# Four chained layers: layer three starts inside layer two's last entry, and layer four splits x one entry earlier

**Profile.** How to read it: one execution, slowest core, us unless ns; L and a number is a source line. 1 busy time by engine, 2 the same in 40 slices (tenths; PEclk the granted TensorE clock), 3 DMA queues, 4 the chain that set the end, 5 groups by cost and what they waited for, 6 DMA issues and landing times. The chain is left out here.

```text
span 3739.4 us, 40628 instructions
## 1 busy us (share of the span) xinstructions
PE 3314.9 (89%) x13808; PEld 1992.9 (53%) x13808; DVE 2402.2 (64%) x2086; ACT 1403.4 (38%) x1487; POOL 1526.8 (41%) x798
## 2 busy tenths in 40 slices
PE   4999999999999999999999999999998795677776
PEld 2444444454454454454454457777776684455554
DVE  2766666667666666666666747777776515367666
ACT  1452552542542633633634532222222222244343
POOL 1563463462562652643643643333333002133435
PEclk7999999999999999999999999999999897798988
DMA  3433423423413514604505500000000202000000
GB/s 95 110 98 84 112 78 102 96 72 102 117 51 102 136 33 113 147 10 125 141 20 132 130 12 30 27 32 24 22 22 12 105 1 118 12 23 34 34 22 34
DMA packets 70373, 259.02 MB, mean 69 GB/s; under 512 B 12336, under 2 KB 16048, under 8 KB 62768
## 3 DMA queue, kind: packets, MB, share of 16 engines
q1 hardware_dynamic: 54192, 172.84, 14.5%
q0 software_dynamic: 16000, 83.89, 10.6%
HBM read 47.76 MB, written 33.55 MB: 22 GB/s over the span
## 5 line engine op out<-in xcount | busy, mean ns | idle before, releaser
L1234 DVE TENSOR_REDUCE l_mcol<-psum 128x1 f32<-128x1024 f32 x640 | 769.8, 1222 | 398.2 <-PE psum L889 395.2
L739 ACT ACTIVATE l_probs<-psum 128x1024 f32<-128x1024 f32 x640 | 631.2, 1024 | 554.0 <-PE psum L889 317.0
L889 PE MATMUL psum<-l_stack 96*128 96x512 f32 (+2 forms) x2304 | 744.1, 445 | 75.8 <-ACT l_probs L739 33.2
L625 POOL TENSOR_TENSOR l_sums<-l_sums,l_probs 128x1024 f32<-128x1024 f32 x256 | 655.8, 2562 | 116.3 <-ACT l_probs L739 104.8
L889 PEld LDWEIGHTS psum<-l_stack 96*128 96x128 f32 (+2 forms) x2304 | 400.2, 192 | 490.6 <-ACT l_probs L739 181.3
L1001 PE MATMUL psum<-l_probs,l_v 128*32 128x512 f32 x2048 | 270.9, 604 | 0.0
L1035 PE MATMUL psum<-l_stack 128*128 128x512 f32 x768 | 252.9, 437 | 0.0
L1044 PE MATMUL psum<-l_probs,l_v 128*128 128x512 f32 x512 | 241.9, 595 | 1.4 <-ACT l_probs L739 1.4
L2343 POOL TENSOR_TENSOR l_sum<-l_sum,l_probs 128x1024 f32<-128x1024 f32 x48 | 120.1, 2502 | 214.1 <-ACT l_probs_hi L2401 214.1
L625 POOL TENSOR_TENSOR l_sums<-l_probs 128x1024 f32<-128x1024 f32 x48 | 114.5, 2386 | 224.7 <-ACT l_probs L739 195.7
L1476 POOL TENSOR_TENSOR l_acc<-l_acc,l_probs 128x1024 f32<-128x1024 f32 x48 | 134.7, 2807 | 146.0 <-ACT l_probs L1537 146.0
(11 more groups left out here) (276 smaller groups left out, 6061.0 us busy)
## 6 DMA issues: line engine op xcount, KB each, us to landing
l_stack<-l_probs SPq DMA_DIRECT2D x384, 128.0 KB, 2.9
l_sums<-l_probs POOLq DMA_DIRECT2D x48, 1024.0 KB, 7.0
l_x<-x SPq DMA_DIRECT2D x32, 1024.0 KB, 4.9
l_sums<-l_probs POOLq DMA_DIRECT2D x48, 512.0 KB, 4.9
l_stack<-l_combined SPq DMA_DIRECT2D x16, 1024.0 KB, 6.6
l_stack<-l_qm_km SPq DMA_DIRECT2D x16, 1024.0 KB, 4.6
l_sums<-l_probs SPq DMA_DIRECT2D x8, 1024.0 KB, 4.5
l_combined<-x SPq DMA_DIRECT2D x8, 1024.0 KB, 6.0
```

Of the source, the lines that this page charges most:

```text
L625: pool.tensor_tensor(dst, dst if t > 1 else pr[:, tile_at[hd, 0] % RING], pr[:, tile_at[hd, t] % RING], ALU.add)\
L739: act.activation(pr[:, e % RING], slots.tile(f"s_{hd}_{t}")[:], ACT.Exp, scale=scale).then_inc(exped.sem, 1)
L889: mm = pe.matmul(out, l, r[:, h * HALF:(h + 1) * HALF], start=i == 0, stop=i == len(left) - 1)
L1234: dve.tensor_reduce(mcol[:, i, t:t + 1], slots.tile(job)[:], AX.X, ALU.max).then_inc(slots.free_sem(job), 1)
```

**Starting point.**

| what | us |
|---|---|
| measured time, median of three | 3734.07 |
| the profiled execution's own time | 3741.09 |
| its span | 3739.4 |
| TensorE matmul busy in the span | 3314.9 (89%) |
| VectorE busy | 2402.2 (64%) |
| ScalarE busy | 1403.4 (38%) |
| GpSimd busy | 1526.8 (41%) |
| TensorE busy from 2895 to 2928 us (33 us) | 5.22 |
| TensorE busy from 3150 to 3175 us (25 us) | 0.00 |
| TensorE busy from 3320 to 3390 us (70 us) | 56.37 |
| VectorE busy from 3320 to 3390 us (70 us) | 50.12 |

**Reference program.**

```python
x = _L0_conv_ref(x, ...)   # group norms, convolutions, 8-head attention, two wide heads, feed-forward

# second layer
h = group_norm(x) * gn_scale + gn_bias
q, k, v = wq @ h + bq, wk @ h + bk, wv @ h + bv
attn = softmax(einsum('bci,bcj->bij', q, k) * C ** -0.5)
x = x + wp @ einsum('bij,bcj->bci', attn, v) + bp

# third layer
xbar = x - mean(x, axis=2)
cov = matmul(xbar, xbar^T) / M
An = cov / trace(cov)
Y, Z = Newton-Schulz iterations on An        # products of 256x256 matrices
scale1 = sigmoid(w2 @ relu(w1 @ mean(x)))
scale2 = sigmoid(u2 @ relu(u1 @ mean_of_rows(sqrt(cov))))
z = (scale1 + scale2) * x
x = relu((z - bn_mean) * inv + bn_beta) + x

# fourth layer
q, k, v = Wq @ x + bq, Wk @ x + bk, Wv @ x + bv     # q, k of 32 rows
out = (v @ softmax(q^T k)^T) * gamma + x
```

**Change tried.** The third layer's Block is gone: its engines' programs follow the second's in the same one. The third layer's loads of samples 0 to 6, set-up, the statistics and centring of samples 0 and 1 and the batch norm's constants are called from the second layer's last entry; sample 7 is loaded once the second layer's last store has landed. Before it overwrites PSUM, TensorE waits for the second layer's reads of it. In the fourth layer the split of x is made for entry n + 2 near the end of entry n, the front's places move two or three ahead, and the maxima row moves from the entry's end to place 28. The loop holds two turns of two entries instead of three, and more entries stand outside it. In the hand-over from first to second layer the "k1" job moves ahead of the last waits.

```diff
@@ layer0, last entry
-            if not follows:
-                begin(act, "k1")      # now straight behind begin(act, "k0")
@@ tensor
+            else:
+                begin(pe, "k1")
             stat(n, 2, "stat_post")
             if follows:
                 front_job(n + 1, "v1")
             else:
-                begin(pe, "k1")
@@ layer1
+    begin_after = {1: "stats0", 3: "stats1", 5: "batch_norm", 7: "centre"}
...
+            else:
+                sp.wait_ge(v_full.sem, v_full.at(n, VPARTS))
+                sp.wait_ge(q_lo.sem, q_lo.at(n, CK))
+                sp.wait_ge(xb_ready.sem, xb_ready.at(n, CK))
+                begin(sp)
...
+                if not follows and t == STAT_AFTER - 1:
+                    begin(pool)
...
+                if not follows and t in begin_after:
+                    begin(dve, begin_after[t])
...
+    def den_drained(eng):
+        slots.wait_drained(eng, B - 1, "den")
+
+    def out_drained(eng):
+        eng.wait_ge(po_read.sem, po_read.at(B - 1, CK))
@@ layer2
+    def begin_sync(sp):
+        sp.wait_ge(before.sem, before.at(B - 2, 16))
+        load(sp, 0)
         sp.dma_start(wt[:], w2).then_inc(w_in.sem, 16)
         sp.dma_start(vec[:], v2).then_inc(w_in.sem, 16)
+        for u in range(1, B - 1):
+            load(sp, u)
+
+    def sync(sp):
+        sp.wait_ge(before.sem, before.at(B - 1, 16))
+        load(sp, B - 1)
...
         trace(1)
+        before_den(pe)
         for u in range(B):
...
+            if u + 2 == HALF_B:
+                before_out(pe)
...
+    def begin_vector(dve, part):
+        if part == "batch_norm":
+            batch_norm(dve)
+        elif part == "centre":
+            for u in range(2):
+                centre(dve, u)
+        else:
+            sample_stats(dve, int(part[-1]))
...
-        centre(0)
         norm(0)
-        centre(1)
         norm(1)
-        batch_norm()
@@ layer3
-    front = {3: "q", 6: "k", 9: "v0", 12: "v1"}
-    front |= {15 + 2 * t: f"max{t}" for t in range(NT)}
+    front = {1: "q", 4: "k", 7: "v0", 10: "v1"}
+    front |= {12 + 2 * t: f"max{t}" for t in range(NT)}
+    ROW_AT = 28
+    LEADING_AT = 27
@@ scalar, entry
             exp(n, 1)
-            if followed:
-                leading(n + 1, 1 - u, turn + u)
             for i in range(NT * QUARTERS):
...
+                if followed == 2 and i == LEADING_AT:
+                    leading(n + 2, u, turn + 1)
+
+            if followed:
+                maxima_row(n + 1, 1 - u)
             slots.wait_full(act, n, "den")
...
-            if followed:
-                maxima_row(n + 1, 1 - u)
@@ tensor, entry
-            if followed:
-                maxima_row(n + 1)
+                if followed and i == ROW_AT:
+                    maxima_row(n + 1)
@@ vector, entry
-                if followed and i == 0:
-                    x_rests(n + 1, 1 - u)
...
+                if followed == 2 and i in (LEADING_AT, LEADING_AT + 2):
+                    x_rest(n + 2, u, (i - LEADING_AT) // 2)
@@ vector, before the entries
-        x_rests(0, 0)
+        for c in range(CK):
+            x_rest(0, 0, c)
         for i in sorted(front):
             front_part(0, 0, front[i])
+            if front[i] == "v1":
+                for c in range(CK):
+                    x_rest(1, 1, c)
```

More of the change, by code:

```diff
@@ L160 @@
     begin_vector: object = None
+    drained: tuple = ()
 class Memory:
@@ L860, in entry @@
                 begin(act, "k0")
+                begin(act, "k1")
             act.wait_ge(gn[2][1].sem, gn[2][1].at(n, 4))
@@ L1429, in begin_sync, with sync @@
         sp.sem_inc(stored.sem, 16)
-    def sync(sp):
+    def sync(sp, begin):
         def entry(n, follows):
@@ L1445, in sync @@
         entry(B - 1, False)
-        sp.wait_ge(stored.sem, 16 * (B + 1))
     def rstd(pool, n):
@@ L1464, in begin_gpsimd, with gpsimd @@
             query_rests(pool, 0)
-    def gpsimd(pool):
+    def gpsimd(pool, begin):
         def entry(n, follows):
@@ L1721, in begin_vector, with vector @@
             key_rest(dve, 0, int(part[1]))
-    def vector(dve):
+    def vector(dve, begin):
         def value_rest(n, j):
@@ L1776, in vector, with layer2 @@
         entry(B - 1, False)
-    return Layer(sync, gpsimd, scalar, tensor, vector, stored, begin_sync, begin_gpsimd, begin_scalar, begin_tensor, begin_vector)
-def layer2(nc, sems, common, x_in, x_out, w2, v2):
+    def den_drained(eng):
+        slots.wait_drained(eng, B - 1, "den")
+    def out_drained(eng):
+        eng.wait_ge(po_read.sem, po_read.at(B - 1, CK))
+    return Layer(sync, gpsimd, scalar, tensor, vector, stored, begin_sync, begin_gpsimd, begin_scalar, begin_tensor, begin_vector, (den_drained, out_drained))
+def layer2(nc, sems, common, before, x_in, x_out, w2, v2):
     R = C // 8
@@ L1863, in layer2, with load @@
     bn_step = Signal(sems, nc, "l2_bn_step", 0)
[L1865 to L1869, removed]
+    def load(sp, u):
+        sp.dma_start(x[:, u], x_in[u].rearrange("(c p) n -> p c n", p=P)).then_inc(x_loaded[u].sem, 16)
+    def begin_sync(sp):
+        sp.wait_ge(before.sem, before.at(B - 2, 16))
+        load(sp, 0)
         sp.dma_start(wt[:], w2).then_inc(w_in.sem, 16)
         sp.dma_start(vec[:], v2).then_inc(w_in.sem, 16)
-        for u in range(1, B):
-            load(u)
+        for u in range(1, B - 1):
[3 more added lines that the diff above has]
+        load(sp, B - 1)
         for u in range(B):
@@ L1879, in sync, with begin_gpsimd @@
         sp.wait_ge(stored.sem, 16 * B)
-    def gpsimd(pool):
+    def begin_gpsimd(pool):
         pool.memset(power[:, 0], -0.5).then_inc(set_up.sem, 1)
@@ L1888, in gpsimd @@
         pool.tensor_tensor(bn[:, 1], bn[:, 0], power[:, 0], ALU.pow).then_inc(set_up.sem, 1)
+    def gpsimd(pool):
         for u in range(B):
@@ L1942, in scalar, with tensor @@
                        .then_inc(acts[u].sem, 1)
-    def tensor(pe):
+    def tensor(pe, before_den, before_out):
         pe.wait_ge(w_in.sem, 32)
@@ L2059, in tensor, with batch_norm @@
         second_layers(1)
+    def batch_norm(dve):
+        mean_bn, beta_bn, gamma_bn, var_bn = (vec[:, i * CK:(i + 1) * CK] for i in range(4))
+        dve.wait_ge(w_in.sem, 32)
+        dve.tensor_scalar(bn[:, 0], var_bn, BN_EPS, None, ALU.add).then_inc(bn_step.sem, 1)
+        dve.memset(eye[:], 0.0).then_inc(bn_step.sem, 1)
+        dve.wait_ge(set_up.sem, 3)
+        dve.tensor_tensor(bn[:, 2], bn[:, 1], gamma_bn, ALU.mult).then_inc(bn_step.sem, 1)
+        dve.wait_ge(bn_step.sem, 3)
+        dve.tensor_tensor(bn[:, 4], bn[:, 2], mean_bn, ALU.mult).then_inc(bn_step.sem, 1)
+        dve.wait_ge(bn_step.sem, 4)
+        for c in range(CK):
+            dve.tensor_scalar(eye[:, c, c * P:(c + 1) * P], ident, 1.5, None, ALU.mult)
+        dve.tensor_tensor(bn[:, 3], beta_bn, bn[:, 4], ALU.subtract).then_inc(bn_step.sem, 1)
+        dve.wait_ge(bn_step.sem, 5)
@@ new lines, in wait_own, with sample_stats @@
+    def wait_own(dve, u, step):
+        dve.wait_ge(vecs[u].sem, vecs[u].done(0, step))
+    def sample_stats(dve, u):
+        dve.wait_ge(x_loaded[u].sem, 16)
+        for c in range(CK):
+            for h in range(NHALF):
+                last = dve.bn_stats(stats[:, u, c, h], x[:, u, c, h * HALF:(h + 1) * HALF])
+        last.then_inc(vecs[u].sem, 1)
+        wait_own(dve, u, "stats")
+        dve.sem_inc(vecs[u].sem, 1)
+        for c in range(CK):
+            last = dve.bn_aggr(moments[:, u, :, c], stats[:, u, c])
+        last.then_inc(vecs[u].sem, 1)
@@ new lines, in centre @@
+    def centre(dve, u):
+        wait_own(dve, u, "mean")
+        if u >= 2:
+            slots[u - 2].wait_full(dve, f"xt{XT - 1}")
+        for c in range(CK):
+            dve.tensor_scalar(xbar[:, u % 2, c], x[:, u, c], moments[:, u, MEAN, c:c + 1], None, ALU.subtract).then_inc(vecs[u].sem, 1)
+    def begin_vector(dve, part):
[6 more added lines that the diff above has]
+            sample_stats(dve, int(part[-1]))
@@ L2061, in vector @@
     def vector(dve):
-        mean_bn, beta_bn, gamma_bn, var_bn = (vec[:, i * CK:(i + 1) * CK] for i in range(4))
         b2 = vec[:, 8:12]
[L2065 to L2101, removed]
@@ L2108, in norm @@
             dve.tensor_reduce(small(TRACE), slots[u].bank[:, 0:CK], AX.X, ALU.add).then_inc(vecs[u].sem, 1)
-            wait_own(u, "trace")
+            wait_own(dve, u, "trace")
             dve.tensor_scalar(small(NORM), small(TRACE), float(N), None, ALU.mult).then_inc(vecs[u].sem, 1)
-            wait_own(u, "norm")
+            wait_own(dve, u, "norm")
             dve.reciprocal(small(INV_NORM), small(NORM)).then_inc(vecs[u].sem, 1)
-            wait_own(u, "inv_norm")
+            wait_own(dve, u, "inv_norm")
             dve.tensor_scalar(small(INV_NORM2), small(INV_NORM), -0.5, None, ALU.mult).then_inc(vecs[u].sem, 1)
-        centre(0)
         norm(0)
-        centre(1)
         norm(1)
-        batch_norm()
         for u in range(B):
             if u + 2 < B:
```

(41 more changed lines are left out.)

**Estimate beforehand.** TensorE, 89% busy, was taken as the bound, so only its idle time could be won: net 22 us in the passage from second to third layer plus 36 us in the fourth layer, 3734 - 58 = 3676 us, range 3658 to 3697.

**Outcome.** Change in run time: -1.4%.

| | us |
|---|---|
| before, median | 3734.12 |
| after, median of four | 3680.40 (3678.36 to 3681.97) |
| ratio | 0.9855, 95% interval 0.9838 to 0.9873 |
| after, once more beside before (3733.91) | 3682.70, ratio 0.9859, interval 0.9842 to 0.9875 |

The change wins 53.7 us, and 51.2 us the second time. The profiled execution of before was itself 7 us above its median (3741.09 against 3734), so the two spans (3739.4 and 3677.5 us) differ by more than that.

The account below looks back on a forecast made before the run.

Parts of the forecast that it names:

- The wait for the low half of x: Fourth layer, each entry but the last: TensorE's wait beyond the 43.2 us start-up goes, winning 30.8 us.
- The q products on the lower clock behind it: Fourth layer: 12 products after that wait take 0.85 us a pair, not 0.47; 1.5 us back in seven entries, 10 us.
- The maxima row inside the entry: Fourth layer: the row no longer ends an entry, saving 1.18 us before the scores eight times, 8 us at best.
- 10 us of new waits: Fourth layer: about 10 us lost because the q job precedes the third tile's scores and VectorE has less slack.
- 2 us at the start of the fourth layer: Fourth layer's start: a 2 us cost because sample 1 is now split before the maxima.
- The passage: Second to third layer: sample 2's statistics start near 2906.3 instead of 2930.5, removing 24 us; net 22 us.
- The moved VectorE work: Second layer's last entry: about 10 us in four pieces, in tiles where VectorE idles 1.90 us; overhang charged 2 us.
- The feared opposite: Fourth layer: q products (5.1 us) and 6.70 us split on the path, 83 us more, 3764 us; slower given 0.03.

**Why the prediction was right, and where a step missed.**

The forecast was 3676 us (3658 to 3697), 58 us faster; it came out at 3680.4 us, 53.7 us faster, and 51.2 us faster the second time.

**The main cause** is the fourth layer: from its first operation to the end it fell from 565.2 to 527.1 us (another profile of the old code showed 561.7), and with this layer alone changed the kernel was 40.7 us faster. What did it is the earlier split of x, since with the split alone, the front's places and the maxima row as before, the kernel was 42.4 us faster. The second cause is the passage from second to third layer: from the second layer's last reciprocal to the fourth layer's first operation 279.3 us became 261.9 us.

- **The wait for the low half of x, forecast at 30.8 us: right.** TensorE waited 30.8 us in seven entries before and not at all after.
- **The q products on the lower clock behind it, forecast at 10 us: the right place, undersized.** With the split alone the same 1484 products took 344.2 us instead of 358.2, so 14.0 us, and the q products account for it: from first to last start, the twelve of an entry took 2.5 to 2.6 us instead of 4.2 to 4.8. By the forecast's own rates, six pairs at 0.85 us that take 0.47 at the full clock, it was 2.3 us an entry and 16 us in seven; it counted 1.5 us of each. In the whole change the q products stand right behind the entry's first products, where the clock is still low behind the waits between two entries (0.50 from 3329.3 to 3336.1 us in one entry), and they take 3.5 to 3.9 us.
- **The maxima row inside the entry, up to 8 us, against 10 us of new waits: right that they about cancel, but both were undersized.** Behind the earlier split, the new places cost 22 us in seven entries: 9.1 us more wait for the maxima, 2.0 us for the rest of v, 10.0 us of slower products. The early row gave 16 us back. Net, the seven entries are 6 us longer than with the split alone, and the whole layer takes 527.1 us instead of 520.3.
- **2 us at the start of the fourth layer, where sample 1 is now split ahead of the maxima: not seen.** From the layer's first operation to its first row of maxima it was 56.1 us and is 55.7 us.
- **The passage, forecast at 24 us before costs: this is the step that missed.** The forecast let TensorE go on at once and let only VectorE's order count, so that sample 2's statistics would follow the last division after two short normalisations. They did not. The transposes of sample 0 share a PSUM bank with its trace, and VectorE reads the trace only behind 6.55 us of reciprocal and 2.36 us of division; TensorE waited 10.04 us for it. The trace of sample 1 stands behind those transposes, and VectorE waited 6.25 us more for that. So the statistics of sample 2 followed the division 19.1 us sooner than before and not 24, and the stretch became 17.4 us shorter. With the normalisation of sample 0 put ahead of the reciprocal, TensorE's wait was 0.25 us, the stretch fell by another 11.0 us and the kernel took 3670.4 us.
- **The moved VectorE work, charged at 2 us: no cost can be seen.** From the last but one reciprocal of the second layer to the last it took 81.7 to 81.8 us in the four kernels without the moved work and 80.5 to 80.6 us in the four with it. Why it is 1.2 us shorter, no run shows.
- **The feared opposite, the q products and the split both on the path in seven entries: did not come.** The q products do stand ahead of the third tile's scores (at 3333.20 and 3337.34 us in one entry), but the wait that this would have lengthened did not grow: TensorE waited for the low halves of the probabilities 12.6 us in the fourth layer before and 11.5 us after.

The sum came within 5 us in part by luck: the passage gave 17.4 us instead of 22 and the fourth layer 38.1 us instead of 36, and inside the fourth layer a gain and a cost, both set too low, made up for each other. The remainder cannot be placed: the first two layers, whose loops are unchanged, end up to 12.5 us apart among the profiles of this case (the second layer's last reciprocal at 2883.6 to 2896.1 us). What the earlier "k1" job, one of the products of k, in the hand-over from first to second layer is worth is lost in the same scatter and stays open.

**What to carry to other kernels.**

When work is moved ahead across a stage boundary, follow each short operation that frees a buffer: a 0.15 us read placed behind a 6.55 us reciprocal kept TensorE idle for 10 us. Price a TensorE wait at more than its length, from the products that follow it: the removed waits of the fourth layer brought their own 30.8 us and 14.0 us more in faster products, the one in the passage 9.8 and 1.8 us. And when several places are shifted together, time the one that removes the wait alone; the others may cost as much as they give.

**What was not expected of the hardware.**

**A wait costs clock as well, in the passage too.** The forecast counted this for the q products only. In the 4 us at the end of the 10.04 us wait and behind it the granted clock was 0.50 of full speed, the lower of the two levels (1.2 GHz), and four transposes took 1.11 us; without the wait the clock at the transposes was 1.00, the full one (2.4 GHz), and they took 0.66 us. The Trainium skill, "TensorE: Matmul & The Clock Gate", section "What's actually happening", says that the clock comes from 2.4 GHz through a gate set by how busy TensorE has been, and names 1.2 GHz as the idle level; the trace agrees, with 0.50 behind the idle time and 1.00 without it.

**The same VectorE operation took 1.2 or 3.4 us.** These are the low halves of x over the middle entries of the fourth layer, before (the three numbers behind the count are the shortest, the median and the longest in ns):

```profile
L2531 DVE TENSOR_TENSOR l_x_lo<-l_x,l_x_hi x14: 3362/3388/3419, 3239.0 to 3627.4; 128x1024 fp32r<-128x1024 f32 x14
```

and after:

```profile
L2572 DVE TENSOR_TENSOR l_x_lo<-l_x,l_x_hi x12: 1211/1216/2533, 3260.0 to 3560.3; 128x1024 fp32r<-128x1024 f32 x12
```

The median hides five of the twelve, which took 2.52 or 2.53 us. At the entry's start GpSimd was adding exponentials during both splits (which ran from 3364.84 and 3368.17 us on):

```profile
3363.75 3.42 POOL L2343 TENSOR_TENSOR l_sum<-l_probs 128x1024 f32<-128x1024 f32 x1 [9.59 <-ACT l_probs_hi L2401]
3368.02 2.44 POOL L2343 TENSOR_TENSOR l_sum<-l_sum,l_probs 128x1024 f32<-128x1024 f32 x1 [0.85 <-ACT l_probs_hi L2401]
```

After the change only the first of the two still meets an operation of GpSimd:

```profile
3376.30 5.67 POOL L2369 TENSOR_TENSOR l_res<-l_res,l_x_gamma_bv 128x1024 f32<-128x1024 f32 x2
```

So the move also made a pair of splits faster, from 6.70 to 3.67 us. In all 19 cases where a split met a GpSimd operation, it ended 1.08 or 1.09 us after that operation (here 3368.25, 3371.54 and 3383.05 us, behind 3367.17, 3370.46 and 3381.97), close to the 1.21 us that a split takes alone: it looks as if it got on only once GpSimd was done. The Trainium skill, "GPSIMD Engine Reference", section "1. Specifications", says that GpSimd shares its SBUF interfaces with VectorE and contends with VectorE instructions that have two SBUF inputs, as this one has; the trace agrees, with 3.39 us beside GpSimd and 1.22 us without it.
